# Zero stores moved from the first stage to the second, filler transposes at the start, masked maximum in thirds in three steps

**Trace summary.** How to read it: one execution, slowest core, us unless ns; L and a number is a source line. 1 busy time by engine, 2 the same in 40 slices (tenths; PEclk the granted TensorE clock), 3 DMA queues, 4 the chain that set the end, 5 groups by cost and what they waited for, 6 DMA issues and landing times. The chain is left out here.

```text
span 632.4 us, 15168 instructions
## 1 busy us (share of the span) xinstructions
PE 564.0 (89%) x5243; PEld 432.3 (68%) x5244; DVE 391.5 (62%) x1239; ACT 363.7 (58%) x740; POOL 201.8 (32%) x389
## 2 busy tenths in 40 slices
PE   4999979888999999999999999999778599999930
PEld 2676657664776677667767766776547499999930
DVE  3699957335665576776656865767657535454524
ACT  2466536457676667657665766676343655666603
POOL 3033212002221222133232324232353335555532
PEclk9999979889999999999999999999779899999975
DMA  4589982210265246425633652450065111111132
GB/s 102 164 270 294 213 194 52 50 47 4 50 147 135 63 98 147 113 45 146 157 88 69 155 138 70 106 156 9 3 159 151 41 28 52 45 47 46 46 118 91
DMA packets 30727, 64.93 MB, mean 103 GB/s; under 512 B 5556, under 2 KB 16572, under 8 KB 30668
## 3 DMA queue, kind: packets, MB, share of 16 engines
q1 hardware_dynamic: 28244, 59.61, 37.3%
q0 software_dynamic: 2144, 4.43, 2.6%
q10 hardware_dynamic: 280, 0.11, 0.1%
HBM read 50.36 MB, written 13.78 MB: 101 GB/s over the span
## 5 line engine op out<-in xcount | busy, mean ns | idle before, releaser
L453 POOL TENSOR_TENSOR rstd<-vare,minus_half 128x1 f32<-128x1 f32 x80 | 44.1, 551 | 224.0 <-DVE vare L1402 223.0
L717 PE MATMUL ps<-ring,PT 125*64 125x128 f32 x1536 | 95.9, 279 | 0.0
L580 PE MATMUL ps<-ctxT,t 128*64 128x500 f32 x360 | 91.4, 600 | 0.5 <-ACT t L1099 0.4
L717 PEld LDWEIGHTS ps<-ring,PT 125*64 125x64 f32 x1536 | 85.0, 139 | 3.5 <-issue 1.2
L1020 PE MATMUL ps<-ctxT 128*128 128x128 f32 x560 | 70.6, 280 | 0.0
L1020 PEld LDWEIGHTS ps<-ctxT 128*128 128x128 f32 x560 | 66.8, 195 | 0.5
L705 PEld LDWEIGHTS ps<-kc,P 128*125 128x125 f32 x384 | 48.4, 197 | 22.1 <-issue 15.9
L705 PE MATMUL ps<-kc,P 128*125 128x128 f32 x384 | 57.6, 295 | 5.6 <-ACT P L1217 3.3
L1051 ACT ACTIVATE PT<-ps 125x512 f32<-125x512 f32 x64 | 37.9, 593 | 39.6 <-PE ps L705 39.6
L1276 ACT ACTIVATE ctxT<-ring 128x512 f32 x70 | 40.1, 621 | 34.7 <-PE ps L1020 31.1
L1051 ACT ACTIVATE ctxT<-ps 128x500 f32<-128x500 f32 x94 | 47.0, 614 | 6.9 <-PE ps L574 6.9
(11 more groups left out here) (302 smaller groups left out, 1100.4 us busy)
## 6 DMA issues: line engine op xcount, KB each, us to landing
ring<-in_ctx SPq DMA_DIRECT2D x16, 1344.0 KB
P<-mask_scaled SPq DMA_DIRECT2D x32, 375.0 KB, 5.7
routed<-zeros SPq DMA_DIRECT2D x4, 1950.0 KB, 13.7
ring<-in_ctx SPq DMA_DIRECT2D x16, 156.0 KB
ctxT<-routed SPq DMA_DIRECT2D x35, 65.0 KB, 1.9
wdown<-in_L_ffn_Wdown SPq DMA_DIRECT2D x4, 512.0 KB, 4.3
ring<-expert_out SPq DMA_DIRECT2D x3, 512.0 KB
t<-in_x SPq DMA_DIRECT2D x28, 28.0 KB
```

The source lines that it names most:

```text
L453: nc.gpsimd.tensor_tensor(rstd[:, v:v + 1], vare[:, v:v + 1], minus_half[:], ALU.pow).then_inc(LN[k]["rs"], 1)
L580: m = nc.tensor.matmul(ps[HALF * b:HALF * (b + 1), third, 0:4 * SP], q[:, HALF * b:HALF * (b + 1)], ctxT[:, (t + 2) % RINGT, b, 4 * SP * t ...
L717: m = nc.tensor.matmul(acc[HALF * b:HALF * (b + 1), :], PT[0:SP, c, HALF * b:HALF * (b + 1)], ctx_in[t % RING][0:SP, SC * b + c, :], start ...
```

**Old kernel.**

| | before |
|---|---|
| median of 3 runs (629.77 to 633.9) | 629.89 us |
| the profiled execution's own time | 634.35 us |
| its span | 632.4 us |
| TensorE matmul busy | 564.0 us, 89% |
| VectorE busy | 391.5 us, 62% |
| ScalarE busy | 363.7 us, 58% |
| GpSimd busy | 201.8 us, 32% |
| granted TensorE clock, mean | 0.955 |

**Reference program.**

```python
x = _layernorm(x + _L0_attn_ref(x, qkv_w, qkv_b, proj_w, proj_b))     # 16 heads of 8
x = _layernorm(x + _L0_xattn_ref(x, ctx_1024, ctx_1024, mask))        # 1500 context rows
x = _layernorm(x + _L0_ffn_ref(x, weight_fp8, ...))
x = _layernorm(x + _L1_attn_ref(x, ...))
x = _layernorm(x + _L1_xattn_ref(x, ctx_1024, Wq, bq, Wk, bk, Wv, bv))
x = _layernorm(x + _L1_ffn_ref(x, wg, bg, Wgate, Wup, Wdown))         # top 2 of 8 experts

def _L0_xattn_ref(q, k, v, mask):
    logits = jnp.einsum('bqd,bkd->bqk', q, k) * scale
    logits = logits + mask * NEG
    attn = jax.nn.softmax(logits, axis=-1)
    return jnp.einsum('bqk,bkd->bqd', attn, v)
```

**Patch.** The `routed` zeros are written by eight stores of half the size, one after the mask load of each of the first eight tiles of the second stage; the first four context loads then go with every second of the later tiles of the first stage. TensorE runs ten transposes of the identity into an unused bank before its first step, and eight more in each of the first four. The weights of the first projection, its biases and the rest have semaphores of their own. In steps 0 to 2 of the second stage the masked maximum is taken per third of the scores, then over the three; in step 0 the exponential is taken in thirds too, with three partial sums.

```diff
-        W_A, W_C, Z_ALL = 16 * 6, 16 * 26, 16 * (T // U + 2)
+        CLEARS = 2 * QT
+        CLEARED = U * ZERO // CLEARS
+        W_A, W_C, Z_ALL = 16 * 3, 16 * 26, 16 * (CLEARS + 2)
@@ SyncE's queue, first stage
-            nc.sync.dma_start(qkv_w[:], a["L0_attn_qkv_w"]).then_inc(w_a, 16)
-            nc.sync.dma_start(proj_w[:], a["L0_attn_proj_w"]).then_inc(w_a, 16)
+            nc.sync.dma_start(qkv_w[:], a["L0_attn_qkv_w"]).then_inc(w_q, 16)
             for v, n in ((a["L0_attn_qkv_b"][0:C], BQ), (a["L0_attn_qkv_b"][C:2 * C], BK)):
                 src, dst = col(v, n)
-                nc.sync.dma_start(dst, src).then_inc(w_a, 16)
+                nc.sync.dma_start(dst, src).then_inc(w_b, 16)
+            nc.sync.dma_start(proj_w[:], a["L0_attn_proj_w"]).then_inc(w_a, 16)
...
-                elif n < 2 * (T // U):
-                    z = n - T // U
-                    nc.sync.dma_start(routed[ZERO * z:ZERO * (z + 1), :]...).then_inc(RS["zero"], 16)
-                else:
-                    load_ctx(n - 2 * (T // U))
+                elif n % 2:
+                    load_ctx((n - T // U) // 2)
+            def clear_routed(z):
+                nc.sync.dma_start(routed[CLEARED * z:CLEARED * (z + 1), :]...).then_inc(RS["zero"], 16)
@@ SyncE's queue, second stage
                 load_mask(i)
+                if i < CLEARS:
+                    clear_routed(i)
@@ TensorE
+            def keep_busy(n):
+                for _ in range(n):
+                    nc.tensor.transpose(ps[:, 4, 0:128], ident, ident)
...
                     if isinstance(j, int) and j == 0:
-                        pe.wait_ge(w_a, W_A)
+                        pe.wait_ge(w_q, 16)
...
                     m.then_inc(a_s, 1)
+                if isinstance(r, int) and r == 0:
+                    keep_busy(8)
...
+            pe.wait_ge(w_k, 16)
+            keep_busy(10)
             pipeline(pe, step_a, 4, 2)
@@ TensorE, fused
-                    pe.wait_ge(XS["p"], t + 1)
+                    if t > 0:
+                        pe.wait_ge(XS["p"], t + 1)
...
+                        if t == 0:
+                            if n < 2:
+                                pe.wait_ge(XS["exp"], n + 1)
+                            else:
+                                pe.wait_ge(XS["p"], 1)
                         probabilities(n, XS, P[0], t)
@@ ScalarE, fused, t == 0
+                        for third in range(3):
+                            own = P[0][:, 4 * SP * third:4 * SP * (third + 1)]
+                            nc.scalar.activation(own, own, ACT.Exp, bias=small[:, v, 1:2], scale=SCALE_X,
+                                                 accum_out=first_sums[:, third:third + 1]).then_inc(XS["exp"] if third < 2 else XS["p"], 1)
@@ VectorE, first_largest
+                if t < 3:
+                    for third in range(3):
+                        if third < 2:
+                            dve.wait_ge(XS["third"], 2 * t + third + 1)
+                        else:
+                            dve.wait_ge(XS["s"], t + 1)
+                        own = P[0][:, 4 * SP * third:4 * SP * (third + 1)]
+                        nc.vector.tensor_tensor_reduce(own, ps[:, third, 0:4 * SP], own, 1.0, -3.0e38,
+                                                       ALU.add, ALU.max, first_tops[:, t, third:third + 1]).then_inc(XS["part"], 1)
+                    dve.wait_ge(XS["part"], 3 * t + (4 if t else 3))
+                    nc.vector.tensor_reduce(small[:, v, 0:1], first_tops[:, t, :], AX.X, ALU.max).then_inc(XS["max"], 1)
```

More of the change, by code:

```diff
@@ L169, in program @@
         tops = sb("tops", [128, 2, 3])
+        first_tops = sb("first_tops", [128, 3, 3])
+        first_sums = sb("first_sums", [128, 3])
         act_nudge = sb("act_nudge", [128, 1])
@@ L173, in program @@
         hm = kc[:, K_HM:K_HM + HG]
-        w_k, w_a, w_c, w_dn, w_gt, w_up = sems("w", "constants a c down gate up")
+        w_k, w_q, w_b, w_a, w_c, w_dn, w_gt, w_up = sems("w", "constants qkv biases a c down gate up")
         mk_in, mk_sc, mk_out, pads, setup = sems("s", "mask_loaded mask_scaled mask_stored pads setup")
         wt_pe, wt_act, wt_dve = sems("wt", "pe act dve")
-        moe_pe, moe_act, moe_dve = sems("moe_w", "pe act dve")
+        moe_pe, moe_act = sems("moe_w", "pe act")
         out_st = sem("out_stored")
@@ L250, in program @@
         SLOT = {k: n for n, k in enumerate((1, 3, 4, 5, 6))}
-        XS = group("x0", "t ctA ctD s max nb p pt PTa PTd pv rl res x")
+        XS = group("x0", "third part exp t ctA ctD s max nb p pt PTa PTd pv rl res x")
         XS["ld"] = [sem(f"ctx_loaded{n}") for n in range(RING)]
@@ L257, in program @@
         CS = group("c", "fy res x3 xt xT h hg w2m q2 v2 s am av ao lw lb r2 x4 fb")
-        YS = group("x2", "third top km qT s nb p pt PTa PTd pv rl on ot oT vm xb res x")
+        YS = group("x2", "km qT s nb p pt PTa PTd pv rl on ot oT vm xb res x")
         RS = group("r", "zero x2 xt xT lg lb pf dv scattered table")
@@ L347, in _ @@
                                       a["L1_ffn_Wdown"][es, :, :].rearrange("e d h -> d e h")).then_inc(w_dn, 16)
-                elif n < 2 * (T // U):
-                    z = n - T // U
-                    nc.sync.dma_start(routed[ZERO * z:ZERO * (z + 1), :].rearrange("(p k r) c -> p k (r c)", p=128, r=ZR),
-                                      zeros[:].rearrange("p r c -> p (r c)").unsqueeze(1).to_broadcast([128, ZERO // 128 // ZR, ZR * (C + 2)])
-                                      ).then_inc(RS["zero"], 16)
-                else:
-                    load_ctx(n - 2 * (T // U))
+                elif n % 2:
+                    load_ctx((n - T // U) // 2)
+            def clear_routed(z):
+                nc.sync.dma_start(routed[CLEARED * z:CLEARED * (z + 1), :].rearrange("(p k r) c -> p k (r c)", p=128, r=ZR),
+                                  zeros[:].rearrange("p r c -> p (r c)").unsqueeze(1).to_broadcast([128, CLEARED // 128 // ZR, ZR * (C + 2)])
+                                  ).then_inc(RS["zero"], 16)
             rows_pad = TOP * T * (HALF - N)
@@ L583, in scores @@
                     m.then_inc(G["s"], 1)
+                elif G is XS and t < 3:
+                    m.then_inc(XS["third"], 1)
             def first_row():
@@ L679, in step_a @@
                 if live(l):
+                    if isinstance(l, int) and l == 0:
+                        pe.wait_ge(w_a, W_A)
                     pe.wait_ge(a_oT, l + 1)
@@ L904, in scores_by_third @@
                                          ctxT[:, (t + 2) % RINGT, b, 4 * SP * third:4 * SP * (third + 1)], start=True, stop=True)
-                m.then_inc(YS["s"] if third == 2 else YS["third"], 1)
+                m.then_inc(YS["s"] if third == 2 else XS["third"], 1)
             logit(T12)
@@ L1081, in step_a @@
                     if isinstance(j, int) and j == 0:
-                        act.wait_ge(w_a, W_A)
+                        act.wait_ge(w_b, 32)
                     nc.scalar.activation(t128[1][:, 6 + q2, :], ps[:, 7, 0:128], ACT.Identity,
@@ L1152, in fused @@
                     act.wait_ge(XS["nb"], t + 1)
-                    nc.scalar.activation(P[0][:], P[0][:], ACT.Exp, bias=small[:, v, 1:2], scale=SCALE_X,
-                                         accum_out=small[:, v, 2:3]).then_inc(XS["p"], 1)
+                    if t == 0:
+                        for third in range(3):
[3 more added lines that the diff above has]
+                    else:
+                        nc.scalar.activation(P[0][:], P[0][:], ACT.Exp, bias=small[:, v, 1:2], scale=SCALE_X,
+                                             accum_out=small[:, v, 2:3]).then_inc(XS["p"], 1)
                 if live(c):
@@ L1291, in _ @@
         def _(dve):
-            dve.wait_ge(w_a, W_A)
+            dve.wait_ge(w_b, 32)
             dve.wait_ge(setup, 1)
@@ L1321, in first_largest @@
                 v = t % U
-                dve.wait_ge(XS["s"], t + 1)
                 dve.wait_ge(XS["mk"], 32 * (t + 1))
-                nc.vector.tensor_tensor_reduce(P[0][:].rearrange("p (n w) -> p n w", n=3), ps[:, 0:3, 0:4 * SP],
-                                               P[0][:].rearrange("p (n w) -> p n w", n=3), 1.0, -3.0e38,
-                                               ALU.add, ALU.max, small[:, v, 0:1]).then_inc(XS["max"], 1)
+                if t < 3:
+                    for third in range(3):
+                        if third < 2:
+                            dve.wait_ge(XS["third"], 2 * t + third + 1)
+                        else:
+                            dve.wait_ge(XS["s"], t + 1)
[4 more added lines that the diff above has]
+                    nc.vector.tensor_reduce(small[:, v, 0:1], first_tops[:, t, :], AX.X, ALU.max).then_inc(XS["max"], 1)
+                else:
+                    dve.wait_ge(XS["s"], t + 1)
+                    nc.vector.tensor_tensor_reduce(P[0][:].rearrange("p (n w) -> p n w", n=3), ps[:, 0:3, 0:4 * SP],
```

(11 more changed lines are left out.)

**Outcome.** Faster: a run takes 1.5% less time than it did.

The changed kernel took 622.35 us (median of 4 runs, 621.22 to 624.19) beside 631.28 us for the kernel before (629.77 to 633.9). The ratio is 0.985, with a 95% interval of 0.982 to 0.989: about 9.3 us less. Both kernels were run again later beside each other, with medians of 623.56 us (6 runs) and 629.09 us (17 runs) and a ratio of 0.992 (0.990 to 0.994), about 5.0 us less. The two intervals do not overlap, and the first rests on four runs of each kernel, so the gain is known only as about 5 to 9 us, not the 12.5 us forecast. The two traces alone would say 13.0 us (spans 632.4 and 619.4); the experiments show why they say too much.

The account below looks back on a forecast made before the run. The prediction had VectorE and TensorE together pace the first stage, with late tiles of x behind a full DMA, and TensorE full later. It summed 8 + 1.5 + 1 + 3 - 1 = 12.5 us, 629.9 - 12.5 = 617.4 us, range 612 to 624.

Parts of the forecast that it names:

- 2.5 at the start: First four steps of the first stage: 22.28 us against 19.76 settled; 1.5 us and 1 us were counted as savings.
- 1 from the split semaphores: Kernel start: the 1.85 us wait for the projection's bias goes, but fillers and GpSimd's setup remain; 1 us saved.
- 1.5 from the fillers: First steps of the first stage: filler transposes may bring the quick TensorE earlier; 1.5 us saved.
- 3 from the thirds: Second stage: thirds hide most of maximum and exp in its first step, 2 us, plus 1 us in steps 1 and 2.
- 1 us for the stores in the second stage: Second stage: 7.8 MB of stores meet context and mask loads in eight steps, DMA engines half idle; 1 us taken off.
- a gain under 1%: Whole kernel: the outcome of a time within 1% of before, given a chance of 0.13.
- The term of 8 us: Late first stage: without 7.8 MB of zeros, tiles of x come in time; 8 us saved of 9.2 us lost.
- a settled step of 4.94 us: First stage: undisturbed step time from scores groups at 33.33 and 38.27 us; ten steps would take 49.4 us.
- the next two steps, which were to give 1 us: Second stage, steps 1 and 2: the thirds were to save 1 us in both together.
- all savings pass through to the last step: Whole kernel: savings lie before a stretch with TensorE full, so all 12.5 us reach the end.

**Why the prediction was right in kind and too large.**

The forecast was 617.4 us, 12.5 us less than before: 8 us from taking the zero stores out of the first stage, 2.5 at the start (1 from the split semaphores, 1.5 from the fillers), 3 from the thirds, less 1 us for the stores in the second stage. The measured gain was 9.3 us, and 5.0 us when both kernels were run again. The range of 612 to 624 held the 622.35 us, and the direction and the main cause were right. The second measurement, 0.8% faster, is a gain under 1%, to which the forecast had given a chance of 0.13. Two terms were too large, and the sum left out the clock, which gave 2.85 us in the traces. That the time fell well into the range was partly luck: the forecast's own terms as found below, 4.0 for the zeros, 2.3 at the start, 0.9 for the thirds and 0.1 of cost, less 1.1 us lost ahead of the experts, come to an estimated 6 us, or 624 us, the upper end of the range.

**The main cause, and the largest single part, is the move of the zero stores out of the first stage, with the context loads spread out.** Done alone it made the kernel 4.0 us faster (626.7 beside 629.98 us; 4.0 and its interval of 2.7 to 5.3 are from the ratio). With stores and context loads put back into the changed kernel 627.72 us were measured, 2.6 us below before by the ratio; that is what the other parts of the change are worth together, and 4.0 + 2.6 = 6.6 us lies between the two measured gains. In the trace of before, the queue issued the load of the fifteenth tile of x at 59.02 us and TensorE got it at 83.02, while the DMA share was at 1.0 (it waited for the fourteenth and sixteenth too, at 75.02 and 90.69 us, and the granted clock was 0.73 between 84 and 92 us). The rows are from the queue's and TensorE's timelines of the kernel before:

```profile
59.02 0.76 SPq L298 DMA_DIRECT2D t<-in_x  x2
```

```profile
83.02 0.30 PE L663 MATMUL ps<-kc,t 128*128 128x128 f32 x1 [3.07 <-DMA t<-in_x]
```

In all six traces with the zeros moved TensorE never waits for x there. The Trainium skill, "DMA: Bandwidth & Descriptors", section "Queues, rings and completion order", says that on each DMA engine the descriptors of one issuing engine's queue are consumed in ring order. The trace agrees: 56 KB issued behind the zeros and two context tiles were in use only 24 us later. As an estimate from the same trace, 7.9 MB had moved since the first store (27.3 us at 290 GB/s), of about 11 MB of zeros and context issued by then, so some 3 MB stood ahead of the load. Whether the zeros alone or the bunched context loads alone would already delay it was not tested.

**The term of 8 us was mis-sized.** The prediction took a settled step of 4.94 us, from the start of the same eight scores matmuls in two neighbouring steps, and put 9.2 us of loss on the ten last steps of the first stage. Two things were wrong with it. Without any disturbance ten steps there take 51.4 us (51.36 to 51.42 in five of the six traces with the zeros moved, 51.96 in the other), not 49.4: the 4.94 us came from the two steps just ahead of these, and from there on most steps take 5.1 us even where nothing disturbs them. And one execution was taken for all: with the zeros in the first stage the ten steps took 58.64, 53.09 and 55.67 us in three traces. Their mean, 55.8 us, is 4.3 us above 51.5, which fits the 4.0 us of the runs, though three traces say little about a mean.

**The thirds were mis-sized: 3 us forecast, 0.9 us found at equal clock.** With maximum and exp whole again, the stretch from the last scores group of the first stage to the third step of the second takes 42.35 us instead of 41.45, at full clock in both. The step that failed is that taking both in thirds would hide most of the maximum and of the exp. The maximum was ready 0.8 us earlier, but ScalarE was still copying three blocks of expert weights and began the exp 19.13 us after the last scores group, as before (19.07). Only the exp in thirds moved TensorE, by 0.74 us; the next two steps, which were to give 1 us, gave 0.2. If the thirds also keep the clock from falling, which the paragraph on the clock leaves open, they are worth more.

**At the start 2.5 us were forecast, and 2.2 to 2.5 us came, but not from the fillers** (the first stage's sixth scores group starts at 38.27 and 37.87 us before, 35.80 and 35.63 after). Without fillers, the three traces with joined semaphores have the first group at 11.05 to 12.21 us and the sixth at 37.87 to 39.19, the two traces with split ones at 9.80 and 10.00 and at 35.76 and 37.20: the split gave about 2 us where 1 was forecast. Fillers then hold back the first step by about 1 us and make the scores groups quick, so that four steps take 20.0 to 20.1 us in three traces instead of 21.0 to 22.3. In the fourth trace with fillers (stores put back) the second group took 1.77 us all the same, with a granted clock of 0.74 to 0.83 between 14 and 22 us, and the four steps took 21.4. With split semaphores the sixth group starts at 36.5 us in the mean of the four traces with fillers and in the mean of the two without, so the 1.5 us forecast for the fillers are not shown; with the fillers alone left out the kernel took 622.94 us.

**The cost of the stores in the second stage, 1 us forecast, is 0.3 us at most.** From the third step of the second stage to the end of its step loop the kernel before took 304.6 us in both traces, the one with only the stores moved 304.7, the changed one 304.9 and 305.0, and the one with the zeros put back 305.1 without any store in that stretch. One trace stands out, without fillers, with 305.9 us; its granted clock was 0.79 between 140 and 148 us. The claim that all savings pass through to the last step was right up to here.

**What the sum left out is TensorE's clock at the passage between the stages,** from the last scores group of the first to the third step of the second. That passage took 45.2 us in both traces of before and with the zeros moved alone, 41.45 us in both traces of the changed kernel: 3.75 us, of which the thirds are 0.9 at full clock. The rest, 2.85 us, is two falls of the granted clock after idle spells, in which the same transposes and products run at the lower level (full is 2.4 GHz, the lower level 1.2): 48 products take 4.0 us in the second trace of before and 2.84 in the changed kernel. Stretches of the passage in the kernel before, then in the changed one (columns: stretch, length, busy time of TensorE, its weight loads, VectorE, ScalarE and GpSimd, granted clock, DMA share, GB/s):

```profile
116.00:124.00 8.00, 6.32 (x64) 5.92 (x65) 2.25 (x11) 2.82 (x5) 0.58 (x1) 0.79 0.35 79
...
132.00:140.00 8.00, 5.96 (x47) 5.55 (x49) 1.86 (x6) 5.83 (x12) 1.00 (x2) 0.79 0.17 38
```

```profile
107.00:115.00 8.00, 7.15 (x82) 6.41 (x83) 2.75 (x12) 4.95 (x13) 1.02 (x2) 1.00 0.50 118
...
123.00:131.00 8.00, 8.00 (x96) 7.29 (x96) 3.01 (x12) 4.69 (x11) 0.73 (x2) 1.00 0.58 156
```

With one fall and whole maxima the passage took 43.96 us, with none 42.35. The Trainium skill, "TensorE: Matmul & The Clock Gate", section "What's actually happening", has the clock throttled by default and released by activity. The rows agree in direction, since each fall in this passage follows idle spells. What decides whether it falls is not settled. Idle spells of 2.31 us preceded it in four traces, and the same spell in the kernel without thirds was followed by full speed. With thirds it did not fall at the first place in any of four traces, where TensorE idles 1.57 us, but once at the second (zeros put back: the passage took 42.69 us). Without thirds it fell at the first place in four of five. So it may be that the thirds, by the shorter idle spell, keep the clock up most of the time and are worth up to 3.75 us; the runs neither show nor exclude it.

**Two things took back part of the gain or blurred it.** Between the last turned row and the experts the changed kernel takes 57.7 and 57.9 us, where before takes 56.6 and 56.8: 1.1 us lost. All kernels with the split semaphores show it (57.5 to 57.9 us, and 59.0 with the stores put back), also the one with neither fillers nor thirds, and the kernel with only the stores moved does not (56.6 us). Beside each other, the last two run the same instructions to within 0.01 us for 9 us, and then sixteen products take 1.98 us in one and 1.43 in the other, which fits a clock that rises at another moment. Why it does was not tested. And the expert stage took 127.5 to 132.0 us in nine traces with the same instructions; in the longest of them TensorE waited twice, 1.28 and 1.60 us, for a block of routed rows that landed late.

**What to carry to other kernels.**

Before a gap is priced from one trace, ask whether it would be as long in the next execution: the loss from waits for transfers behind a full queue was 1.7, 4.3 and 7.2 us in three traces here, and the 4.0 us that the runs gained is near its mean. Large stores that nobody needs soon belong in a stretch where the DMA engines have room, and small loads needed soon should not be issued behind them on a full queue: here one of 56 KB was in use only 24 us later. Splitting an operation to hide it helps only if the next engine is free when the first part is done: here the maximum came 0.8 us earlier and the exp did not. Look at what that engine does at that moment.

**What the runs showed of the hardware that was not expected.**

- At the start of the kernel the granted clock is reported as 1.00 although the scores groups take 1.77 us instead of 0.98. The durations tell the level there, not the clock column. Only where the groups had been quick first and then slow, with the stores put back, did it report 0.74 to 0.83.
- The slow groups ended of themselves after different steps in kernels with the same start: the third scores group was quick (0.98 us) at 21.09 us in one and slow (1.77 us) at 21.43 us in another.
- Two falls of the clock at the passage cost 2.85 us together; of the five traces with whole maximum and exp, three had two falls, one had one and one had none.
